# Image 0's mix out in four steps, and its first norm as two jobs of the probability loop

### What does this kernel compute?

```python
xn = x / norm(x)                          # 3136 x 32 for each image
sim = xn @ xn.T / 0.5
p = softmax(sim, axis=-1)
p = p + softmax(p, axis=-2)               # the second softmax goes down the columns
y = x - 0.1 * (p @ x)                     # the mix
out = (y - mean(y)) / sqrt(var(y) + 1e-6) * ln_weight + ln_bias   # first norm, over channels
t = t + out
# then a second norm of t, a gate per token, and experts on the chosen tokens
```

### What does the change do?

`mix_out(0)` (a constant, then three parts of the banks) stood after the fourth job of tile TILES + 3. Now the constant goes after its first job and one part after each of the other three. Image 0's centring product, squares and a copy of the centred values become a job "c" after the second job of tile TILES + 10; its averaging product, logarithm and exponential become a job "v" in tile TILES + 13. They go through the ring of banks like similarity jobs. Both are gone from the end, where the remaining products and ScalarE steps stand in a new order. The weight group of tiles 20 to 23 is cut in two, with one more buffer for its weights, and two wide tiles are taken per step one tile earlier than before, at the start of image 1 and at its end.

```diff
-P_BUFS, W_BUFS, Z_SETS = 3, 8, 3
+CENTRE_AT, SPREAD_AT = TILES + 10, TILES + 13
+P_BUFS, W_BUFS, Z_SETS = 3, 8, 4
...
-JOBS += [("p", q // NGR, q % NGR) for q in range(TILES * NGR, IMAGES * TILES * NGR)]
+for _q in range(TILES * NGR, IMAGES * TILES * NGR):
+    JOBS.append(("p", _q // NGR, _q % NGR))
+    if _q % NGR == 1 and _q // NGR in (CENTRE_AT, SPREAD_AT):
+        JOBS.append(("c" if _q // NGR == CENTRE_AT else "v", 0, 0))
...
+OUT_AT = TILES + 3
...
-WEIGHT_GROUPS = [range(0, 5), range(5, 10), range(10, 15), range(15, 20), range(20, 24), range(24, 25)]
+WEIGHT_GROUPS = [range(0, 5), range(5, 10), range(10, 15), range(15, 20), range(20, 22), range(22, 24), range(24, 25)]
...
-        take = min(ready - done, 2 if n % TILES < 4 and n > TILES - 1 or n >= IMAGES * TILES - 3 else 1)
+        take = min(ready - done, 2 if TILES - 1 <= n < TILES + 3 or n >= IMAGES * TILES - 4 else 1)
...
+                elif kind == "c":
+                    pe.wait_ge(tail_const, TAIL_CONST)
+                    pe.wait_ge(y_ev, MIXED)
+                    for h, (c0, w) in enumerate(PARTS4):
+                        end = pe.matmul(bank[:, h, 0:w], centred[:], x4[:, a, c0:c0 + w], start=True, stop=True)
+                    end.then_inc(job_mm, 1)
+                elif kind == "v":
+                    pe.wait_ge(sq_done[a], HALVES)
+                    for h, (c0, w) in enumerate(PARTS4):
+                        end = pe.matmul(bank[:, h, 0:w], block_mean, scale4[a][:, c0:c0 + w], start=True, stop=True)
+                    end.then_inc(job_mm, 1)
...
-            pe.wait_ge(tail_const, TAIL_CONST)
-            pe.wait_ge(job_out, max(j for j in range(len(JOBS)) if ring_of(j) == 0) + 1)
-            for h in range(HALVES):
-                centre(0, 0, h)
             mix(last, 0)
             mix(last, 1)
-            for h in range(HALVES):
-                spread(0, 0, h)
...
+            centre(0, 1, 0)
             for h in range(HALVES):
                 centre(1, 0, h)
-            for h in range(HALVES):
-                centre(0, 1, h)
-            for h in range(HALVES):
-                spread(1, 0, h)
+            spread(1, 0, 0)
+            centre(0, 1, 1)
+            spread(1, 0, 1)
...
+            def centred_out(i):
+
+                bank = ring[ring_of(JOB["c", i, 0])]
+                for h, (c0, w) in enumerate(PARTS4):
+                    act.activation(scale4[i][:, c0:c0 + w], bank[:, h, 0:w], ACT.Square).then_inc(sq_done[i], 1)
+                for h, (c0, w) in enumerate(PARTS4):
+                    end = act.copy(x4[:, i, c0:c0 + w], bank[:, h, 0:w])
+                end.then_inc(job_out, 1)
+
+            def variance_out(i):
+
+                bank = ring[ring_of(JOB["v", i, 0])]
+                for h, (c0, w) in enumerate(PARTS4):
+                    act.activation(scale4[i][:, c0:c0 + w], bank[:, h, 0:w], ACT.Ln, bias=eps2[:, 0:1]).then_inc(job_out if h else log_done[i], 1)
+                act.wait_ge(log_done[i], 1)
+                act.wait_ge(job_out, job_done("v", i, 0))
+                for c0, w in PARTS4:
+                    act.activation(scale4[i][:, c0:c0 + w], scale4[i][:, c0:c0 + w], ACT.Exp, scale=-0.5).then_inc(scaled[i], 1)
...
-                    if (a, b) == (TILES + 3, NGR - 1):
-                        mix_out(0)
+                    if a == OUT_AT:
+                        if b == 0:
+                            constant_out(0)
+                        else:
+                            mix_part(0, b - 1)
+                elif kind == "c":
+                    centred_out(a)
+                elif kind == "v":
+                    variance_out(a)
...
-            act.wait_ge(tail_const, TAIL_CONST)
-            for h in range(HALVES):
-                square(0, 0, h)
-            for h in range(HALVES):
-                inverse(0, 0, h)
             mix_out(IMAGES - 1)
+            square(0, 1, 0)
             for h in range(HALVES):
                 square(1, 0, h)
-            for h in range(HALVES):
-                square(0, 1, h)
+            square(0, 1, 1)
             for h in range(HALVES):
                 inverse(1, 0, h)
-            inverse(0, 1, 0)
+            for h in range(HALVES):
+                inverse(0, 1, h)
             for h in range(HALVES):
                 square(1, 1, h)
-            inverse(0, 1, 1)
             for h in range(HALVES):
                 inverse(1, 1, h)
```

More of the change, by code:

```diff
@@ L1284, in rows_of_sums, with constant_out, mix_part, mix_out @@
                 act.copy(r_row[:], ring[ring_of(JOB["r", i, 0])][:, 0].bitcast(F16)[0:3 * TILES, 0:128]).then_inc(job_out, 1)
-            def mix_out(i):
+            def constant_out(i):
                 act.wait_ge(z_mm, i + 1)
                 act.activation(z_col[:, i:i + 1], z_col_ps[i], ACT.Copy, scale=-MIX * WSCALE / (YSCALE * PSCALE)).then_inc(z_ev, 1)
-                act.wait_ge(z_ev, i + 1)
[L1290 to L1296, removed]
+            def mix_part(i, part):
+                end = WIDE + NARROW
+                rows = slice((QUADS - 1) * C, QUADS * C) if part == 2 else slice(0, 128)
+                cols, src = ((slice(0, WIDE), y_banks[i][:, 0, 0:WIDE]), (slice(WIDE, end), y_banks[i][:, 1, 0:NARROW]),
+                             (slice(end, end + TAIL), y_banks[i][rows, 1, NARROW:NARROW + TAIL]))[part]
+                act.wait_ge(z_ev, i + 1)
+                act.wait_ge(y_mm, (i + 1) * TILES)
+                act.activation(x4[rows, i, cols], src, ACT.Identity, bias=z_col[rows, i:i + 1], scale=-MIX / (PSCALE * YSCALE)).then_inc(y_ev, 1)
+            def mix_out(i):
+                constant_out(i)
+                for part in range(MIXED):
+                    mix_part(i, part)
             def square(i, r, h):
                 c0, w = PARTS4[h]
-                act.wait_ge(cen_mm[i], HALVES * r + h + 1)
+                act.wait_ge(cen_mm[i], HALVES * (r if i else 0) + h + 1)
                 act.activation(scale4[i][:, c0:c0 + w], cen_ps[i][:, h, 0:w], ACT.Square).then_inc(sq_done[i], 1)
@@ L1306, in inverse @@
                 c0, w = PARTS4[h]
-                act.wait_ge(var_mm[i], HALVES * r + h + 1)
+                act.wait_ge(var_mm[i], HALVES * (r if i else 0) + h + 1)
                 act.activation(scale4[i][:, c0:c0 + w], var_ps[i][:, h, 0:w], ACT.Ln, bias=eps2[:, r:r + 1]).then_inc(log_done[i], 1)
-                act.wait_ge(log_done[i], HALVES * r + h + 1)
+                act.wait_ge(log_done[i], (HALVES * r if i else 1) + h + 1)
                 act.activation(scale4[i][:, c0:c0 + w], scale4[i][:, c0:c0 + w], ACT.Exp, scale=-0.5).then_inc(scaled[i], 1)
+            def centred_out(i):
[13 more added lines that the diff above has]
+                    act.activation(scale4[i][:, c0:c0 + w], scale4[i][:, c0:c0 + w], ACT.Exp, scale=-0.5).then_inc(scaled[i], 1)
             def gate_out(h):
@@ L1400, in first_norm @@
                 out = t2[:, i, c0:c0 + w]
-                dve.tensor_tensor(out, cen_ps[i][:, h, 0:w], scale4[i][:, c0:c0 + w], ALU.mult).then_inc(z4_done[i], 1)
+                dve.tensor_tensor(out, cen_ps[i][:, h, 0:w] if i else x4[:, i, c0:c0 + w], scale4[i][:, c0:c0 + w], ALU.mult).then_inc(z4_done[i], 1)
                 dve.wait_ge(z4_done[i], h + 1)
@@ L1474, in _ @@
             end.then_inc(t4_set, 1)
-            summed = 0
+            summed, laid = 0, 0
             for g, tiles in enumerate(GROUPS):
@@ L1479, in _ @@
                     continue
+                laid += 1
                 (i, t0), k = divmod(tiles[0], TILES), len(tiles)
@@ L1483, in _ @@
                 pool.tensor_tensor(out, u_sc[:, i, t0:t0 + k], over[:, tiles[0]:tiles[0] + k, None].broadcast_to([128, k, C]), ALU.mult).then_inc(zs_each, 1)
-                pool.wait_ge(zs_each, i * (Z_ADDS + 1) + t0 // Z_TILES + 1)
+                pool.wait_ge(zs_each, laid)
                 if t0:
```

### What did one profiled run look like?

How to read it: one execution, slowest core, us unless ns; L and a number is a source line. 1 busy time by engine, 2 the same in 40 slices (tenths; PEclk the granted TensorE clock), 3 DMA queues, 4 the chain that set the end, 5 groups by cost and what they waited for, 6 DMA issues and landing times. The chain is left out here.

```text
span 437.0 us, 9054 instructions; the slowest of 8 cores (433.1 to 437.0 us)
## 1 busy us (share of the span) xinstructions
PE 374.7 (86%) x3695; PEld 188.3 (43%) x3695; DVE 371.1 (85%) x453; ACT 318.9 (73%) x572; POOL 82.9 (19%) x90
## 2 busy tenths in 40 slices
PE   6979999886688777889999999989899999999883
PEld 2757767574133432334333333433233333445350
DVE  4878999684799979999999999988699999984753
ACT  1476765565999978998887887767787777776731
POOL 1284444175500000000001130300000330312000
PEclk9899999998969968999999999999899999999998
DMA  6000000011000000000000000000000000000003
GB/s 191 2 2 3 4 1 3 1 38 40 0 1 1 0 0 3 1 0 2 0 1 1 2 0 1 1 3 2 0 1 1 0 1 1 2 1 2 0 3 74
DMA packets 3071, 4.34 MB, mean 10 GB/s; under 512 B 1123, under 2 KB 2005, under 8 KB 3030
## 3 DMA queue, kind: packets, MB, share of 16 engines
q1 hardware_dynamic: 2342, 2.81, 2.3%
q10 hardware_dynamic: 688, 0.96, 1.0%
HBM read 2.11 MB, written 0.82 MB: 7 GB/s over the span
## 5 line engine op out<-in xcount | busy, mean ns | idle before, releaser
L1378 DVE SCALAR_TENSOR_TENSOR b_wid<-b_prob 128x3136 f16<-128x3136 f32 (+1 forms) x50 | 173.5, 3502 | 10.2 <-ACT b_prob L1267 9.8
L1267 ACT ACTIVATE b_prob<-b_ps_p 128x784 f32<-128x784 f32 x138 | 108.8, 831 | 28.9 <-PE b_ps_p L1050 28.7
L1050 PE MATMUL b_ps_p<-right,left 128*128 128x392 f16 (+7 forms) x413 | 102.8, 347 | 18.5 <-ACT b_prob L1267 7.6
L1006 DVE TENSOR_TENSOR b_e_sum<-b_wid,b_e_sum 128x704 f32<-128x704 f32 (+11 forms) x98 | 82.4, 882 | 11.5 <-ACT b_wid L1259 6.9
L1050 PEld LDWEIGHTS b_ps_p<-right,left 128*128 128x128 f16 (+1 forms) x413 | 32.4, 104 | 73.1 <-ACT b_prob L1267 30.0
L1259 ACT ACTIVATE b_wid<-b_ps_p 128x704 f32<-128x704 f32 (+9 forms) x65 | 55.5, 932 | 2.0 <-PE b_ps_p L1050 1.4
L1050 PE MATMUL b_ps_r<-right,left 128*128 128x392 f16 (+9 forms) x137 | 37.1, 353 | 7.6 <-ACT b_wid L1259 4.8
L1109 PE MATMUL b_ps_r<-b_prob,u 128*32 128x512 f32 (+5 forms) x400 | 42.1, 513 | 0.0
L1109 PE MATMUL b_ps_y<-b_prob,u 128*32 128x512 f32 (+5 forms) x400 | 40.3, 499 | 0.0
L1267 ACT ACTIVATE b_prob<-b_ps_r 128x784 f32<-128x784 f32 (+1 forms) x34 | 28.2, 830 | 7.8 <-PE b_ps_r L1050 7.8
L1259 ACT ACTIVATE b_wid<-b_ps_r 128x768 f32<-128x768 f32 (+8 forms) x33 | 31.1, 943 | 0.4 <-PE b_ps_r L1050 0.4
(11 more groups left out here) (303 smaller groups left out, 590.8 us busy)
## 6 DMA issues: line engine op xcount, KB each, us to landing
a_x_cm<-x SPq DMA_DIRECT2D x1, 784.0 KB, 7.5
w_sb<-w SPq DMA_DIRECT2D x2, 256.0 KB
t<-a_x_tile SPq DMA_DIRECT2D x8, 64.0 KB, 2.0
pack<-c_pack ACTq DMA_DIRECT2D x1, 408.0 KB, 8.8
t<-a_x_tile SPq DMA_DIRECT2D x8, 32.0 KB, 1.9
out<-d_o_all SPq DMA_DIRECT2D x1, 256.0 KB, 3.2
out<-d_o_all ACTq DMA_DIRECT2D x1, 256.0 KB, 4.4
pack<-c_pack SPq DMA_DIRECT2D x1, 161.0 KB
```

The costliest lines, as they stand in the source:

```text
L1006: eng.tensor_tensor(total, new, total, ALU.add).then_inc(added, 1)
L1050: end = pe.matmul(out[:, a, :], left[i][:, t * 128:t * 128 + m], right[i][:, n0 + a * h:n0 + (a + 1) * h], start=True, stop=True)
L1267: act.activation(prob[n % P_BUFS][0:m, c * GR:(c + 1) * GR].rearrange("p (a n) -> p a n", a=2), ring[ring_of(JOB["p", n, c])][0:m, :, 0:CH ...
L1378: dve.scalar_tensor_tensor(wid[n % W_BUFS][0:m], p, PSCALE * C1 / C2, p, ALU.add, ALU.mult, accum_out=w_sum[0:m, n:n + 1]).then_inc(w_done, 1)
```

### How long did it take before?

| | |
|---|---|
| time, median of 3 runs | 439.02 us (439.0 to 439.43) |
| the profiled execution | 438.8 us, span 437.0 us (slowest core, core 3) |
| PE busy | 374.7 us (86%) |
| DVE busy | 371.1 us (85%) |
| ACT busy | 318.9 us (73%) |
| POOL busy | 82.9 us (19%) |
| granted clock of the cores | 0.954 to 0.974 |
| 16 mixing products of a tile (L1109), usual, from the timeline | 1.60 us |
| wait of DVE before a widening at 300 to 309 us | 0.70 us each |
| mix out of image 0 on ACT (L1288, L1293, L1294, L1295) | 0.17, 0.69, 0.47, 0.31 us |
| last widening (L1378) on DVE | ends at 395.71 us |
| last sum of z on POOL (L1487) | 392.57 us + 3.51 us |
| image 0's first norm on ACT: squares; Ln and Exp of both parts | 0.93; 0.69 + 0.63 and 0.51 + 0.47 us |
| first centring of image 1 (L1152), wait of PE ahead of it | 1.04 us |

### Did it help?

Run time went up by 0.8%.

The changed kernel takes 443.35 us (median of 4 runs, 442.91 to 443.7) against 439.23 us, slower by 4.1 us by these medians, where 0.8 us less was forecast. The ratio is 1.008 with the interval 1.0058 to 1.0102, some 2.5 to 4.5 us; it leaves out one of the four runs of the kernel before (469.14 us, in a slower state of the chip), which the median of 439.23 counts. The profiled execution has a span of 441.4 us on its slowest core, core 5.

A forecast was written before the change was run, and what follows sets the result against it. TensorE was taken to set the pace from the second image's first similarity job to its last. Terms -2.4 - 0.3 + 2.9 - 0.75 - 0.25 = -0.8 us gave 438.2 us, range 436.3 to 440.4.

The forecast's parts named there:

- The jobs in the loop: Image 0's centring and averaging products in TensorE's stream, where it has hardly any gap: about 1.45 us each, +2.9 us.
- ScalarE's part hides beside the mixing products: In the loop, ScalarE's squares (0.93 us) and copies (some 1.1), then 2.3 us, were to hide beside the mixing products.
- The mix out of image 0 in steps, with the wide products a tile earlier: In the loop: 2.4 of 2.8 us lost come back as the clock should not fall; earlier wide products give 0.3 more.
- most of ScalarE's work fit into its gaps between jobs: Image 0's mix out (0.17 + 0.69 + 0.47 + 0.31 us), in four steps, mostly fits ScalarE's gaps instead of one block.
- The end up to the column sum of z: At the end: 3.3 us leave TensorE; the column sum, done at 398.33 before, comes some 0.75 us earlier, extra wide pair included.
- The norms behind it: At the end: reordered products fill TensorE's 1.04 us wait before image 1's centring, but ScalarE's steps follow in a row: 0.25 us gained.
- the clock falls again: Rival at the image boundary: 2.4 us not won and jobs cost 2 each, 440.5 us; slower overall had chance 0.28.
- the 2.4 us won: Part of the 2.8 us lost around image 0's mix out in the loop, expected back from making it in four steps.
- jobs of 2 us each: Rival's cost for each of image 0's two jobs in the loop, instead of about 1.45 us.

### Why was the prediction wrong?

The main cause of the 4.1 us is that image 0's first norm was taken out of the end, where TensorE had waits, and put into the loop, where TensorE sets the pace and has none. In the loop it adds 3.10 us. The end up to image 1's constant, one extra pair of wide products included, gives back 1.11. And the norms behind that constant take 2.15 us longer: 1.68 because TensorE, now idle for 1.19 us ahead of them, gets half its clock, and 0.48 because of the new order. These three come to 4.14 us; the other steps nearly cancel (-0.99 from the mix out in steps, +0.68 in the experts' stage, +0.37 of scatter ahead of the change). With image 0's norm and the old order put back at the end, and all else as changed, the kernel takes 439.82 us instead of 443.35, no longer to be told from the kernel before. With the norm left in the loop, but products in the wait and the old order behind it, it takes 440.85 us.

Point by point:

- **The jobs in the loop** were forecast at 2.9 us and cost 3.10 (36.75 to 39.85 us for ten tiles). This step was right: TensorE hides nothing here. Making their products a second time cost another 2.80 us. The addition that ScalarE's part hides beside the mixing products held only just: 2.04 us more of ScalarE work cost 1.52.
- **The mix out of image 0 in steps, with the wide products a tile earlier**, was forecast at -2.7 us and brought -0.99, cut weight group and its extra inversion included. This step failed in two ways. First, the size was read from one core. On the slowest core of the profile before, TensorE's clock fell to 0.50 there, and the widening of tile 29 came 6.90 us after that of tile 28. Only two of the eight cores showed that. On the other six the clock was 1.00 and the step took 5.26. Second, the prediction had most of ScalarE's work fit into its gaps between jobs, and there it mostly moved the wait: the step from tile 28 to 29 now takes 3.73 us on all cores, but the one from tile 27 to 28 takes 5.12 instead of 4.13, since the first three ScalarE steps of the mix out stand ahead of tile 28's last jobs. On an undisturbed core the gain of these two steps is 0.54 us. On the two disturbed cores the whole stretch of nine tiles gains 2.1 and 2.5 us, near the forecast.

The two kinds of cores in the trace before, over the same stretch (core 0, then core 3; the granted clock is 1.00 and 0.87), and on core 0 the wait ahead of tile 29's widening, which was 3.47 us on core 3:

```profile
305.00:318.00 13.00, 11.55 (x139) 4.07 (x139) 10.37 (x10) 11.38 (x17) 0.53 (x1) 1.00 0.00 1
...
305.00:318.00 13.00, 11.80 (x127) 3.58 (x126) 8.83 (x5) 9.96 (x15) 0.00 (x0) 0.87 0.00 1
...
312.36 3.42 DVE L1378 SCALAR_TENSOR_TENSOR b_wid<-b_prob 128x3136 f16<-128x3136 f32 x1 [1.83 <-ACT b_prob L1267]
```

- **The end up to the column sum of z** was forecast 0.75 us earlier, the extra wide pair included. It came 1.11 earlier (+0.23 between the last two widenings, -1.34 behind the last). This step held, and was a little too small.
- **The norms behind it** were forecast 0.25 us shorter for the new order and came out 2.15 us longer. This is the step that failed most, and in two ways. First, the prediction named a fall of the clock as the danger at the boundary of the images, not here, though it said itself that GpSimd's sum would end the wait. Without image 0's averaging product TensorE idles 1.19 us, and the clock is then granted at 0.50 for some 7 us on the slowest core; all eight cores show such a fall, the shortest of some 3 us. With two otherwise useless products of 320 columns put in that wait, the clock stayed at 1.00, the stretch fell from 18.98 to 17.30 us and the kernel to 441.24. Second, the new order is worse at full clock: with the products in the wait, the old order took 16.82 us and the new one 17.30. In the new order ScalarE makes image 0's second square ahead of image 1's first logarithm, but its input stands behind image 1's averaging product in TensorE's stream. On the slowest core of the kernel with the wait filled, ScalarE idled 1.38 us for it, and only then began the logarithm on which image 1's chain hangs.
- **The experts' stage**, which the change does not touch and the prediction left out, took 0.68 us longer as a mean of the cores. It goes with the clock too: in this stage the clock falls anyway on most cores, and the stage is the longer, the longer the fall. Of the cores before and after, one had no fall there and took 13.49 us; six had one of some 3 us and took 14.50 to 14.73; nine had one of some 7 us and took 15.91 to 16.21. Three of the nine were of the kernel before, six of the changed one. With image 0's norm back at the end all eight had the long fall (15.98 us), though nothing at the end was changed from the kernel before. What sets its length was not found out, so this share can't be put down to the change.

The granted clock (column ahead of the last two) of one core of each kind, in this order: core 6 before, then cores 2 and 0 of the changed kernel.

```profile
413.00:426.00 13.00, 10.79 (x150) 6.08 (x118) 7.50 (x24) 3.85 (x10) 0.00 (x0) 1.00 0.01 3
...
417.00:431.00 14.00, 12.46 (x150) 6.80 (x119) 7.67 (x25) 4.02 (x11) 0.04 (x1) 0.88 0.01 2
...
416.00:431.00 15.00, 13.29 (x134) 8.53 (x121) 7.69 (x25) 4.03 (x11) 0.05 (x1) 0.77 0.01 2
```

The range was missed by 2.95 us. The side on which the time might end was seen ("the clock falls again"), at the wrong place, and its price was added up wrongly: without the 2.4 us won and with jobs of 2 us each, the prediction's own terms give -0.3 + 4 - 0.75 - 0.25 = +2.7 us, so 441.7 us and not 440.5, and 441.7 lies outside the stated range.

### What carries over to other kernels?

- Ahead of moving work out of the end into a loop, see whether the engine that does it is the one that sets the loop's pace. Here TensorE had gaps at the end, where it waited for VectorE and GpSimd, and none in the loop: 3.1 us paid for 1.1.
- Ahead of removing products from TensorE's stream, look at which wait they stand in. If what is left is idle time, the products behind it may run at half clock, and a few products into a free bank can cost less than that (here two gained about 2 us).
- Read a gain of the clock on all cores before it goes into a sum: one that the slowest core shows and six of eight don't is worth a part of itself. And look at the tiles on both sides: a wait that has gone from one tile may stand ahead of its neighbour.

### What did the runs show of the hardware?

- Ahead of the fall at the end there was an idle stretch of only 1.19 us. On core 5 of the changed kernel the clock was 1.00 through it and 0.50 from 397.9 us on, while TensorE made the products of one column that had begun at 397.59; on the other cores it fell 0.5 to 2.6 us behind the start of these products. Four of the profiled kernels have this wait unfilled, and 28 of their 32 cores fell. The other four (the kernel before, the one with image 0's norm back at the end, and the two with extra products) have products there, and none of their 32 cores fell. Which core falls is not in the code alone: two of the four that kept the clock ran the old order, where the stretch behind the constant took 16.83 us instead of 18.52 and more.
- GpSimd's addition of 128 x 160 sums took 0.52 us when VectorE stood idle and that of 128 x 64 took 3.57 us beside a widening. TensorE's column sum, which waits for the latter, began at 397.59 us, just behind its end, so here it is the last widening that sets when the column sum may start. Both from the kernel after, core 5:

```profile
336.79 0.52 POOL L1525 TENSOR_TENSOR b_z_sum<-b_z_sum,b_z_new 128x160 f32<-128x160 f32 x1
...
393.87 3.57 POOL L1525 TENSOR_TENSOR b_z_sum<-b_z_sum,b_z_new 128x64 f32<-128x64 f32 x1
```

The Trainium skill, "GPSIMD Engine Reference", section "1. Specifications", says that GpSimd shares its SBUF interfaces with VectorE and contends with VectorE instructions that have two SBUF inputs. The widening reads `prob` as both of its inputs; the trace agrees with 3.57 against 0.52 us. Splitting the last weight group in two therefore made the addition smaller and not shorter (3.51 us before).
